# LayerNorm from per-tile statistics, joined with the stage that reads it, in a graph and feed-forward kernel

## The chip, the core and the metric

The kernel runs on one core of a Trainium2 chip. A core has five engines that work side by side, each with an instruction queue of its own: TensorE (PE) multiplies matrices, VectorE (DVE), ScalarE (ACT) and GpSimd (POOL) work on elements, SyncE (SP) issues transfers. Data lies in SBUF (128 partitions), matrix products land in PSUM, in 8 banks; inputs and large tables lie in the chip's HBM and are moved by DMA. Engines wait for each other by semaphores. The metric is the time of one execution on the device in microseconds (us), the median of several runs.

## What is computed

3125 nodes with 256 features each (x) pass four stages, each with a residual sum: a graph attention layer, an attention over 64 learned slices, a two-layer graph network with a feed-forward part, and a mixture of four experts behind a router that is itself a graph attention. Cut to what matters here, the LayerNorms and what reads them:

```python
def _layernorm(x, axis=-1, eps=1e-05):
    m = jnp.mean(x, axis=axis, keepdims=True)
    v = jnp.var(x, axis=axis, keepdims=True)
    return (x - m) / jnp.sqrt(v + eps)

x = x + graph_attention(_layernorm(x))            # 53125 edges, 8 heads of 32
x = x + slice_attention(_layernorm(x))            # 8 heads of 64
h = _layernorm(x)
for l in range(2):                                # the same edges
    h = _layer_norm(attention(h, l) @ Wo[l] + h, ln_g[l], ln_b[l])   # * g + b
x = x + relu(h @ w1 + b1) @ w2 + b2               # 256 -> 1024 -> 256
h = _layernorm(x)
x = x + experts(h, router(h))                     # 4 experts, 256 -> 512 -> 256, exact gelu
```

The stages are named here instead of written out; each LayerNorm is over the 256 features of a node.

## The kernel before

The 3125 rows are 25 tiles (T) of 125 rows (P), held in SBUF as [125, 25, 256] in float32: X is the residual stream, H (Hs, Hin, Hout, Hlast) a normalized copy. One such array has 3.2 MB. While an edge stage of the graph network runs, H is parked in HBM.

The program is a row of blocks. `run_block` gives each engine its part of one or more phases, written in order; at a block's end all engines meet at a barrier, and the semaphores are cleared. Within a block an engine works through its phases in the order in which they are given. In the order of time:

- sorting the edges of both graphs (to 1036 us), loading X;
- norm, `table_phase` (per tile: transpose on PE, copy on ACT, two products, two evacuations on DVE, one store of a table row block), `edge_phase` (gathers rows of the table per edge), `mix_phase`;
- norm, `slice_phase`, `token_phase`, `spread_phase`;
- norm, park, and twice: unpark, `table_phase`, `edge_phase`, `mix_phase`, norm with gamma and beta, park; then unpark and `ffn_phase` with Relu;
- norm, `route_table_phase`, `route_phase`, `gate_phase`, `ffn_phase` with Gelu over four experts, and the store.

`norm_phase` (L121) works on all 25 tiles at a time: a sum over the features on DVE (L156), subtraction of the mean (L137), a Square on ACT into a scratch array (L185), its sum on DVE (L164), a square root on ACT (L187), the reciprocal (L168), the multiplication (L142), and with gamma and beta two more passes (L147). POOL takes the last 8 tiles of the passes L137, L142 and L147, DVE the other 17.

`park_phase` (L2083) writes H to HBM, `unpark_phase` (L2095) reads it back, each in two transfers (112 and 13 partitions) and a block of its own; `mix_phase` also reads the parked rows as its residual (L1106). `table_phase` knows an argument `park` that writes H behind the table's stores; the kernel before doesn't use it.

Weights are loaded by the first instructions of SP in the block that uses them, and PE, mostly DVE and ACT too, wait for all of them before their first instruction. `slice_phase` and `ffn_phase` let POOL copy five tiles at a time into a staging buffer (`stage_rows`, L1166), from which PE transposes (L198).

Of the kernel before, what the change touches and what calls it, by code (L numbers as in the profile page):

```python
# [15 lines left out]
P = 125  # L16
T = N // P
D = 256
# [102 lines left out]
def norm_phase(nc, c, ctx, tag, x, h, scratch, gamma=None, beta=None, shared=True):  # L121


    parts = ((0, 9), (9, 17), (17, T))
    own = parts[:2] if shared else parts
    st = sb(nc, ctx, f"stats{tag}", [P, 3, T])
    gb = sb(nc, ctx, f"gb{tag}", [P, 2, D]) if gamma is not None else None
    (total, centred, centred_pool, squared, summed, scaled, root, recip, out, out_pool, gin) = (
        c.sem(f"{v}{tag}") for v in ("ln_total", "ln_cent", "ln_centp", "ln_sq", "ln_sum", "ln_scale", "ln_root",
                                     "ln_recip", "ln_out", "ln_outp", "ln_gb"))  # L130
    steps = 1 if gamma is None else 3

    def wide(row, lo, hi):
        return st[:, row, lo:hi].unsqueeze(2).to_broadcast([P, hi - lo, D])

    def centre(eng, lo, hi, done):
        eng.tensor_tensor(h[:, lo:hi, :], x[:, lo:hi, :], wide(1, lo, hi), ALU.subtract).then_inc(done, 1)  # L137

    def finish(eng, lo, hi, done):

        eng.wait_ge(recip, 1)
        eng.tensor_tensor(h[:, lo:hi, :], h[:, lo:hi, :], wide(2, lo, hi), ALU.mult).then_inc(done, 1)  # L142
        if gamma is not None:
            eng.wait_ge(gin, 32)
            for k, op in ((0, ALU.mult), (1, ALU.add)):
                eng.wait_ge(done, k + 1)
                eng.tensor_tensor(h[:, lo:hi, :], h[:, lo:hi, :],  # L147
                                  gb[:, k, :].unsqueeze(1).to_broadcast([P, hi - lo, D]), op).then_inc(done, 1)

    def sync(sp):  # L150
        if gamma is not None:
            sp.dma_start(gb[:, 0, :], rows(gamma, P)).then_inc(gin, 16)
            sp.dma_start(gb[:, 1, :], rows(beta, P)).then_inc(gin, 16)

    def vector(dve):
# [4 lines left out]
        for lo, hi in own:  # L160
            centre(dve, lo, hi, centred)
# [17 lines left out]
    def scalar(act):  # L179
        for i, (lo, hi) in enumerate(parts):  # L180
            if i < len(own):
                act.wait_ge(centred, i + 1)
            else:
                act.wait_ge(centred_pool, 1)
# [2085 lines left out]
```

## Time and profile before

| what | us |
|---|---|
| median of 3 runs (lowest, highest) | 5867.71 (5867.38, 5873.51) |
| the profiled execution, its own time | 5875.64 |
| its span, from first to last instruction | 5873.9 |
| busy: PE, DVE, POOL, ACT | 4137.2 (70%), 3884.8 (66%), 2027.0 (35%), 1355.3 (23%) |
| mean granted clock of TensorE | 0.737 of full speed |

The span begins a little after the measured time and ends a little before it; the 1.7 us between them are not in the trace. The shares are means over stages that have different limits, so they say little about a stage of 50 us. For such a stage one reads when its first and its last instruction start, and who was busy in between. A granted clock of 0.50 means that TensorE was at the lower of its two levels (1.2 GHz, full speed is 2.4 GHz), which the trace shows where it has been idle.

### The profile page before, as it was taken

What the parts mean: (1) busy time and instruction counts of PE and PEld (TensorE: products, weight loads), DVE (VectorE), ACT (ScalarE), POOL (GpSimd) and SP (SyncE); (2) the same over time, 40 slices, a digit from 0 to 9 for tenths busy, and PEclk for the clock granted to TensorE, in tenths of its full rate; (3) what the DMA queues carried; (4) which work ended last, traced back from release to release, by engine and by line L of the source; (5) the groups of instructions that cost most, each with busy time, mean ns of one, the idle gap of its engine ahead of it and who ended that gap; (6) DMA issues with size and microseconds to landing.
All of it is one profiled execution on the core that took longest, in us unless ns stands there. A gap on an engine that the chain in (4) does not pass through costs nothing. (4 is left out here: it accounts for less than half of the span.)

```text
span 5873.9 us, 67494 instructions
## 1 busy us (share of the span) xinstructions
PE 4137.2 (70%) x16628; PEld 2889.5 (49%) x16628; DVE 3884.8 (66%) x7602; ACT 1355.3 (23%) x5316; POOL 2027.0 (35%) x1980
## 2 busy tenths in 40 slices
PE   3776366578787658478788755787777385777698
PEld 3443343245555346345555533555554264666476
DVE  8899898388888845458888863888886322333222
ACT  0332132122222122022222211222221122222122
POOL 0000000166556310236656521656552205774000
PEclk9767566777777778687777767777777695555899
DMA  0210110265555400145555624555554200100100
GB/s 22 70 61 27 37 65 21 74 170 157 156 153 158 88 11 0 49 129 158 157 152 157 154 50 126 161 153 161 152 155 91 61 0 8 10 9 6 33 0 22
DMA packets 184893, 503.17 MB, mean 86 GB/s; under 512 B 48565, under 2 KB 69440, under 8 KB 183555
## 3 DMA queue, kind: packets, MB, share of 16 engines
q0 software_dynamic: 128512, 387.54, 24.6%
q1 hardware_dynamic: 56043, 111.68, 6.4%
q8 instruction: 143, 2.34, 0.2%
q14 instruction: 195, 1.60, 0.1%
HBM read 466.06 MB, written 33.00 MB: 85 GB/s over the span
## 5 line engine op out<-in xcount | busy, mean ns | idle before, releaser
L838 POOL DMA_INDIRECT G_x<-table,idx x1464 | 1489.2, 1017 | 1271.8 <-PE bank L863 632.0
L863 PE MATMUL bank<-G_x,E_x 128*125 128x264 f32 x2928 | 1041.2, 491 | 176.2 <-DVE agg L993 170.2
L863 PEld LDWEIGHTS bank<-G_x,E_x 128*125 128x125 f32 x2928 | 690.9, 243 | 418.9 <-issue 260.9
L855 PE MATMUL bank<-ktab,ET_x 125*128 x1464 | 608.9, 506 | 72.2 <-ACT ET_x L1051 31.6
L918 DVE TENSOR_TENSOR prod_x<-G_x,bank 128x512 f32<-128x512 f32 x732 | 497.2, 679 | 215.5 <-DMA G_x<-table,idx 190.0
L983 DVE TENSOR_TENSOR G_x<-G_x 128x512 f32<-128x512 f32 x732 | 497.9, 680 | 0.0
L925 DVE TENSOR_REDUCE score_x<-prod_x 128x16 f32<-128x512 f32 x732 | 493.6, 674 | 1.0
L1733 POOL DMA_INDIRECT G_r<-rtable,idx_f x356 | 365.7, 1027 | 151.6 <-issue 97.6
L1051 ACT COPY ET_x<-bank 125x128 f32<-125x128 f32 x732 | 191.8, 262 | 972.7 <-PE bank L848 961.9
L855 PEld LDWEIGHTS bank<-ktab,ET_x 125*128 125x128 f32 x1464 | 298.7, 253 | 148.0 <-issue 130.7
L993 DVE TENSOR_TENSOR agg<-agg,bank 125x264 f32 x732 | 302.9, 414 | 98.7 <-issue 76.9
L1034 ACT ACTIVATE away_x<-iota_d,negr 128x125 f32<-128x125 f32 x732 | 294.7, 403 | 23.7 <-PEq L88 23.4
L848 PE MATMUL bank<-ident,E_x 128*125 128x128 f32 x732 | 285.4, 390 | 17.0 <-ACT E_x L1040 12.0
L848 PEld LDWEIGHTS bank<-ident,E_x 128*125 128x125 f32 x732 | 177.9, 243 | 173.4 <-issue 127.9
L1261 DVE TENSOR_TENSOR plus_x<-bank,b_x 125x256 f32<-125x256 f32 x100 | 42.5, 425 | 291.4 <-PE bank L1233 291.4
L953 DVE TENSOR_TENSOR_SCAN fore_x<-pens_x,fore_x,bank 8x512 f32<-8x512 f32 x180 | 227.3, 1263 | 8.6 <-PE bank L871 5.4
L871 PE MATMUL bank<-ident,most_x 128*8 128x128 f32 x732 | 127.7, 333 | 149.5 <-DVE most_x L940 149.5
L1040 ACT ACTIVATE E_x<-away_x 128x125 f32<-128x125 f32 x732 | 217.1, 297 | 0.0
L606 ACT ACTIVATE junk_e<-bank,minus_e 125x125 f16<-125x125 f32 x425 | 147.8, 411 | 298.2 <-PE bank L640 298.1
L263 POOL IOTA loops<- 25x125 int32 x1 | 0.2, 234 | 603.2 <-POOLq L88 603.2
L963 DVE TENSOR_TENSOR_SCAN top_x<-pens_x,fore_x 8x1024 f32<-8x1024 f32 (+1 forms) x93 | 208.1, 2237 | 0.0
L1233 PE MATMUL bank<-w_x,mid_x 128*125 128x256 f32 x800 | 177.9, 381 | 12.4 <-ACT mid_x L1248 12.4
(520 smaller groups left out, 7274.2 us busy)
## 6 DMA issues: line engine op xcount, KB each, us to landing
G_x<-table,idx POOLq DMA_INDIRECT x1464, 3.6
table<-out_t SPq DMA_DIRECT2D x75, 224.0 KB
b_r_e<-edge_rows_e SPq DMA_DIRECT2D x21, 610.4 KB
b_code_e<-edge_rows_e SPq DMA_DIRECT2D x42, 273.4 KB
b_r_f<-edge_rows_f SPq DMA_DIRECT2D x14, 610.4 KB
b_code_f<-edge_rows_f SPq DMA_DIRECT2D x28, 273.4 KB
G_r<-rtable,idx_f POOLq DMA_INDIRECT x356, 2.4
Hin<-park SPq DMA_DIRECT2D x2, 2800.0 KB
```

Source lines behind the costliest of these rows:

```text
L838: pool.indirect_dma_start(G[:, n % RING, i, 0:ROW], None, table, bass.IndirectOffsetOnAxis(ap=idx[:, W * n + i:W * n + i + 1], axis=0)).th ...
L848: pe.transpose(et_bank[0:P, 0:128], E[:, n % ERING, :], ident[:, :]).then_inc(s_etm, 1)
L855: pe.matmul(kx[n % 2][:, 0:D], ET[:, n % 2, :], ktab[:, bass.ds(at, 1), :].rearrange("p o n -> p (o n)"), start=True, stop=True).then_inc( ...
L863: mm = pe.matmul(out_bank[n % 2][0:P, 0:ZC], E[:, n % ERING, :], G[:, n % RING, i, D:CELL], start=(i == 0), stop=(i == W - 1))
L918: dve.tensor_tensor(prod[:, n % 2, :, :], G[:, n % RING, :, 0:D], kx[n % 2][:, 0:D].unsqueeze(1).to_broadcast([128, W, D]), ALU.mult).then ...
L925: dve.tensor_reduce(score[:, (n // SB) % 2, n % SB, :, :], prod[:, n % 2, :, :].rearrange("p w (h d) -> p w h d", h=8), AX.X, ALU.add).the ...
L953: dve.tensor_tensor_scan(fore[:, j % 2, lo * 128:hi * 128], pens[:, j % 2, lo * 128:hi * 128], st_bank[i][0:8, 0:(hi - lo) * 128], start, ...
L983: dve.tensor_tensor(v, v, G[:, n % RING, :, ROW:CELL].unsqueeze(3).to_broadcast([128, W, 8, 32]), ALU.mult).then_inc(s_msg, 1)
L993: dve.tensor_tensor(row, row, out_bank[n % 2][0:P, 0:ZC], ALU.add).then_inc(s_agg, 1)
L1034: act.activation(away[:, n % 2, :], iota[:, 0:P], ACT.Abs, bias=negr[:, n:n + 1]).then_inc(s_abs, 1)
L1040: act.activation(E[:, n % ERING, :], away[:, n % 2, :], ACT.Relu, bias=1.0, scale=-1.0).then_inc(s_e, 1)
L1733: pool.indirect_dma_start(G[:, n, i, 0:RC], None, rtable, bass.IndirectOffsetOnAxis(ap=idx[:, W * n + i:W * n + i + 1], axis=0)).then_inc( ...
```

## The change

- **Statistics.** `norm_phase` becomes the class `Norm`. DVE runs one BN_STATS per tile (25 in all), which writes six values per row: count, mean and sum of squared deviations for each of two halves of the row's elements. Nine small operations on [125, 25] make the mean, the reciprocal of the deviation and minus their product; the square root among them is ACT's. Then each tile is normalized by one instruction: the 13 even tiles by DVE (`tensor_scalar`), the 12 odd ones by ACT (Identity with scale and bias). POOL has no part in it, and the scratch array is gone. Gamma and beta are applied by DVE alone, five tiles at a time.
- **One block.** Each norm shares a block with the stage that reads it; between the graph layers, and before the feed-forward part, the mix ahead of it too. `ready` makes the reader wait tile by tile: PE in the two table phases, POOL in the slice and the feed-forward phase, where it waits for all 25 tiles ahead of its first copy. SP issues the reader's weights at the block's start.
- **Parking.** H is still written to HBM, by `table_phase` itself, behind its table stores. It isn't read back for the table phases or for the feed-forward phase; `mix_phase` still reads it as its residual.
- **Weights of the experts.** They are loaded in the router table's block, by SP behind all else of that block, and SP waits until they have landed. In the expert phase nobody waits for them.

The diff, cut to its core (the removed `norm_phase`, `park_phase` and `unpark_phase` stand above in words):

```diff
+class Norm:
...
+    def ready(self, eng, t):
+        if self.gamma is not None:
+            eng.wait_ge(self.affine, 2 * (t // GT + 1))
+        elif t % 2:
+            eng.wait_ge(self.odd, t // 2 + 1)
+        else:
+            eng.wait_ge(self.even, t // 2 + 1)
...
+    def vector(self, dve):
+        six, st = self.six, self.st
+        then = in_order(dve, self.step)
+        for t in range(T):
+            dve.bn_stats(six[:, t, :], self.x[:, t, :]).then_inc(self.seen, 1)
+        dve.wait_ge(self.seen, T)
+        then(dve.tensor_tensor(st[:, 0, :], six[:, :, 1], six[:, :, 4], ALU.subtract))
...
+        dve.wait_ge(self.root, 1)
+        then(dve.reciprocal(st[:, 2, :], st[:, 3, :]))
+        then(dve.scalar_tensor_tensor(out=st[:, 0, :], in0=st[:, 1, :], scalar=-1.0, in1=st[:, 2, :], op0=ALU.mult, op1=ALU.mult))
+        for t in range(0, T, 2):
+            dve.tensor_scalar(self.h[:, t, :], self.x[:, t, :], st[:, 1, t:t + 1], st[:, 2, t:t + 1], ALU.subtract,
+                              ALU.mult).then_inc(self.even, 1)
+        if self.gamma is not None:
+            dve.wait_ge(self.gin, 32)
+            for g in range(G):
+                hi = GT * (g + 1)
+                dve.wait_ge(self.even, (hi + 1) // 2)
+                dve.wait_ge(self.odd, hi // 2)
+                v = self.h[:, GT * g:hi, :]
+                for k, op in ((0, ALU.mult), (1, ALU.add)):
+                    if k:
+                        dve.wait_ge(self.affine, 2 * g + 1)
+                    dve.tensor_tensor(v, v, self.gb[:, k, :].unsqueeze(1).to_broadcast([P, GT, D]), op).then_inc(self.affine, 1)
+
+    def scalar(self, act):
+        act.wait_ge(self.step, 5)
+        act.activation(self.st[:, 3, :], self.st[:, 0, :], ACT.Sqrt).then_inc(self.root, 1)
+        act.wait_ge(self.step, 9)
+        for t in range(1, T, 2):
+            act.activation(self.h[:, t, :], self.x[:, t, :], ACT.Identity, bias=self.st[:, 0, t:t + 1],
+                           scale=self.st[:, 2, t:t + 1]).then_inc(self.odd, 1)
...
@@ table_phase and route_table_phase, tensor @@
         def turn(t):
+            ready(pe, t)
...
@@ slice_phase and ffn_phase, gpsimd @@
+        for t in range(T):
+            ready(pool, t)
...
+class FfnWeights:
...
+    def landed(self, eng):
+        eng.wait_ge(self.loaded, 64 * self.E)
+
+    def ahead(self):
+        def sync(sp):
+            self.sync(sp)
+            self.landed(sp)
...
@@ ffn_phase, tensor, scalar and vector @@
-        pe.wait_ge(win, 64 * E)
+        if ready is not None:
+            weights.landed(pe)
...
@@ program @@
+                run_block(nc, c, norm.phase(), tables(e, 0, H, norm))
+            layer(1, ktab, agg)
...
+                run_block(nc, c, mixed(e, 0, H), norm.phase(), tables(e, 1, H, norm))
+            layer(2, ktab, agg)
...
+                run_block(nc, c, mixed(e, 1, H), norm.phase(), dict(sync=weights.sync),
+                          ffn_phase(nc, c, e, "_d", H, X, weights, ACT.Relu, None, ident, bank, norm.ready))
...
+                    run_block(nc, c, norm.phase(), route_table_phase(nc, c, f, H, a, rtable, adst, ident, bank, norm.ready),
+                              weights.ahead())
```

How the instructions stand now. DVE between graph layers 1 and 2, before (L1124 is the mix's residual sum, scr_n the scratch array of squares, gbn gamma and beta, out_t the table's rows; the branches are a block's end and the next one's start):

```order
L1124 TENSOR_TENSOR Hout<-Hout,bank 125x256 x25
L30 UNCONDITIONAL_BRANCH
L43 UNCONDITIONAL_BRANCH
L156 TENSOR_REDUCE statsn<-Hout 125x25
...
L137 TENSOR_TENSOR Hout<-Hout,statsn 125x2304
L137 TENSOR_TENSOR Hout<-Hout,statsn 125x2048
L164 TENSOR_REDUCE statsn<-scr_n 125x9
L164 TENSOR_REDUCE statsn<-scr_n 125x8 x2
...
L168 RECIPROCAL statsn<-statsn 125x25
L142 TENSOR_TENSOR Hout<-Hout,statsn 125x4352
L147 TENSOR_TENSOR Hout<-Hout,gbn 125x4352 x2
...
L772 COPY out_t<-bank 125x512
```
and in the changed kernel (sixn holds the BN_STATS results):

```order
L1120 TENSOR_TENSOR H<-H,bank 125x256 x25
L152 BN_STATS sixn<-H 125x6 x25
L154 TENSOR_TENSOR statsn<-sixn 125x25
L155 SCALAR_TENSOR_TENSOR statsn<-statsn 125x25
...
L162 RECIPROCAL statsn<-statsn 125x25
L163 SCALAR_TENSOR_TENSOR statsn<-statsn 125x25
L165 TENSOR_SCALAR H<-H,statsn 125x256 x13
L177 TENSOR_TENSOR H<-H,gbn 125x1280 x10
L768 COPY out_t<-bank 125x512
```
The block's end between residual sum and statistics is gone, and so are the one between the norm and the table's first copy and the wait for ACT's squares; 25 + 9 + 13 + 10 instructions stand in the place of 12.

SP from layer 1's mix to layer 2's table, before (wo_m is the mix's weight, w_t and wk_t the table's):

```order
L1103 DMA wo_m<-in_L_gnn_Wo 128x2x256
L1106 DMA Hout<-park 112x6400
L1106 DMA Hout<-park 13x6400
...
L152 DMA gbn<-in_L_gnn_ln_g 125x256
L153 DMA gbn<-in_L_gnn_ln_b 125x256
...
L2089 DMA park<-Hout 112x6400
L2089 DMA park<-Hout 13x6400
...
L2101 DMA Hin<-park 112x6400
L2101 DMA Hin<-park 13x6400
...
L711 DMA w_t<-in_L_gnn_Wk 128x2x256
L711 DMA w_t<-in_L_gnn_Wv 128x2x256
L712 DMA wk_t<-in_L_gnn_Wq 128x2x256
```
and in the changed kernel, first the same place (the end of the table's stores, with pens_x of the edge stage behind it, follows after):

```order
L1099 DMA wo_m<-in_L_gnn_Wo 128x2x256
L1102 DMA H<-park 112x6400
L1102 DMA H<-park 13x6400
L145 DMA gbn<-in_L_gnn_ln_g 125x256
L146 DMA gbn<-in_L_gnn_ln_b 125x256
L706 DMA w_t<-in_L_gnn_Wk 128x2x256
L706 DMA w_t<-in_L_gnn_Wv 128x2x256
L707 DMA wk_t<-in_L_gnn_Wq 128x2x256
L714 DMA table<-out_t 112x512
```
The second place, at the end of layer 1's table:

```order
L714 DMA table<-out_t 112x512
L714 DMA table<-out_t 13x512
L717 DMA park<-H 112x6400
L717 DMA park<-H 13x6400
L30 UNCONDITIONAL_BRANCH
L31 UNCONDITIONAL_BRANCH
L827 DMA pens_x<-pen 8x1025 x30
```
The table's weights moved to a place behind the parked rows and ahead of the mix's end, one of the two transfers of parked rows back is gone, and the write to `park` stands between the last table store and the block's end.

SP from the router table (rtable) to the expert weights (w_x, b_x), before:

```order
L1639 DMA rtable<-own_r 112x25x20
L1639 DMA rtable<-own_r 13x25x20
L30 UNCONDITIONAL_BRANCH
L31 UNCONDITIONAL_BRANCH
L1725 DMA pens_r<-pen_f 4x1025 x22
...
L1996 DMA vec_g<-in_L_ffn_b_gat 125x16
...
L30 UNCONDITIONAL_BRANCH
L31 UNCONDITIONAL_BRANCH
L1195 DMA w_x<-in_L_ffn_W 128x2x512
L1196 DMA w_x<-in_L_ffn_W 128x4x256
L1198 DMA b_x<-in_L_ffn_b 128x4x1
L1199 DMA b_x<-in_L_ffn_b 125x256
```
and in the changed kernel:

```order
L1663 DMA rtable<-own_r 112x25x20
L1663 DMA rtable<-own_r 13x25x20
L1187 DMA w_x<-in_L_ffn_W 128x2x512
L1188 DMA w_x<-in_L_ffn_W 128x4x256
L1190 DMA b_x<-in_L_ffn_b 128x4x1
L1191 DMA b_x<-in_L_ffn_b 125x256
...
L30 UNCONDITIONAL_BRANCH
L31 UNCONDITIONAL_BRANCH
L1750 DMA pens_r<-pen_f 4x1025 x22
```
The 16 transfers of the experts' weights moved from the last block to the router table's, behind its stores.

## Rows read from the trace of the kernel before

**Rows 1.** Busy time by stretch: window, length; PE, PEld, DVE, ACT, POOL; PEclk, DMA share, GB/s.

```profile
1055.70:1098.25 42.55, 0.72 (x4) 0.71 (x4) 27.49 (x11) 7.34 (x5) 14.08 (x2) 0.50 0.10 28
2048.48:2099.50 51.02, 0.00 (x0) 0.00 (x1) 27.20 (x10) 7.34 (x5) 16.00 (x8) 0.50 0.10 31
2436.55:2504.98 68.43, 0.71 (x4) 0.71 (x4) 27.20 (x10) 7.34 (x5) 14.08 (x2) 0.50 0.38 105
3483.62:3574.74 91.12, 4.14 (x9) 2.22 (x10) 43.97 (x13) 8.07 (x7) 31.66 (x4) 0.53 0.29 82
4551.86:4642.29 90.43, 0.00 (x0) 0.00 (x1) 43.98 (x13) 7.34 (x5) 33.43 (x9) 0.51 0.33 98
4832.43:4868.47 36.04, 0.71 (x4) 0.71 (x4) 27.20 (x10) 6.06 (x4) 14.09 (x2) 0.51 0.01 1
5463.79:5487.41 23.62, 0.00 (x0) 0.00 (x0) 0.00 (x0) 0.00 (x0) 1.77 (x5) 0.50 0.75 200
```
**Rows 2.** Timeline: start us, us, engine, line, operation, tiles, count; 991 and 2620 us.

```profile
991.33 0.39 DVE L549 TENSOR_SCALAR first_f<-first_f 125x25 f32<-125x25 f32 x2
...
2619.96 0.68 DVE L983 TENSOR_TENSOR G_x<-G_x 128x512 f32<-128x512 f32 x1
...
2620.56 0.68 DVE L925 TENSOR_REDUCE score_x<-prod_x 128x16 f32<-128x512 f32 x1
```
**Rows 3.** Timeline of the norm before graph layer 1, park and unpark.

```profile
2436.55 6.82 DVE L156 TENSOR_REDUCE statsh<-X 125x25 f32<-125x6400 f32 x1 [0.93 <-PEq L88]
...
2443.62 8.17 DVE L137 TENSOR_TENSOR H<-X,statsh 125x2304 f32<-125x2304 f32 x2
...
2459.49 4.69 DVE L142 TENSOR_TENSOR H<-H,statsh 125x4352 f32<-125x4352 f32 x1
...
2468.56 0.76 SPq L2089 DMA_DIRECT2D park<-H  x2
...
2482.01 0.74 SPq L2101 DMA_DIRECT2D Hin<-park  x2
...
2499.76 0.40 SPq L711 DMA_DIRECT2D w_t<-in_L_gnn_Wk  x1
...
2504.98 0.37 ACT L757 COPY ht_t<-bank 128x250 f32<-128x250 f32 x1 [45.87 <-PE bank L732]
```
**Rows 4.** Groups by line and form: shapes, count, busy us, mean ns, idle us before.

```profile
L963 DVE TENSOR_TENSOR_SCAN top_x<-pens_x,fore_x 8x1024 f32<-8x1024 f32 x90 | 204.5, 2272 | 0.0
...
L1117 DVE TENSOR_TENSOR agg<-agg,rz_m 125x1280 f32<-125x1280 f32 x15 | 22.4, 1493 | 0.5
...
L1114 DVE RECIPROCAL rz_m<-rz_m 125x200 f32<-125x200 f32 x3 | 4.2, 1403 | 0.1
...
L557 DVE TENSOR_SCALAR hot_e<-step_iota_e,first_e 125x128 f32<-125x128 f32 x25 | 8.6, 342 | 0.0
...
L1248 ACT ACTIVATE mid_x<-bank,b_x 128x375 f32<-128x375 f32 x80 | 45.9, 574 | 209.9 <-PE bank L1222 209.9
```
**Rows 5.** Timeline: the slice stage's start, and the end of layer 1's table.

```profile
2080.50 0.40 SPq L1306 DMA_DIRECT2D wfx<-in_L_ffn_W_fx  x1
...
2080.66 1.77 POOL L1166 COPY hs_s<-Hs 125x256 f32<-125x256 f32 x5
...
2099.50 2.35 PE L198 MATMUL bank<-ident,hs_s 125*128 125x125 f32 x10 [70.77 <-DMA wsl<-in_L_ffn_W_slice]
...
2576.04 0.69 DVE L772 COPY out_t<-bank 125x512 f32<-125x512 f32 x1 [1.29 <-PE bank L744]
...
2579.89 0.60 SPq L831 DMA_DIRECT2D pens_x<-pen  x2
...
2579.91 0.69 ACT L1034 ACTIVATE away_x<-iota_d,negr 128x125 f32<-128x125 f32 x2 [7.80 <-PEq L88]
```
**Rows 6.** Timeline of DVE in layer 1's mix and the norm behind it.

```profile
3455.36 0.75 DVE L1124 TENSOR_TENSOR Hout<-Hout,bank 125x256 f32<-125x256 f32 x2 [7.86 <-DMA Hout<-park]
...
3512.76 16.80 DVE L147 TENSOR_TENSOR Hout<-Hout,gbn 125x4352 f32<-125x4352 f32 x2
```

More of the change, by code:

```diff
@@ L117, in setup_phase @@
     return dict(gpsimd=gpsimd)
[L121 to L155, printed above, removed]
-        dve.tensor_reduce(st[:, 0, :], x[:, :, :], AX.X, ALU.add).then_inc(total, 1)
-        dve.wait_ge(total, 1)
-        dve.tensor_scalar(st[:, 1, :], st[:, 0, :], 1.0 / D, None, ALU.mult).then_inc(total, 1)
-        dve.wait_ge(total, 2)
-        for lo, hi in own:
-            centre(dve, lo, hi, centred)
-        for i, (lo, hi) in enumerate(parts):
-            dve.wait_ge(squared, i + 1)
-            dve.tensor_reduce(st[:, 0, lo:hi], scratch[:, lo:hi, :], AX.X, ALU.add).then_inc(summed, 1)
-        dve.wait_ge(summed, 3)
-        dve.tensor_scalar(st[:, 2, :], st[:, 0, :], 1.0 / D, LN_EPS, ALU.mult, ALU.add).then_inc(scaled, 1)
-        dve.wait_ge(root, 1)
-        dve.reciprocal(st[:, 2, :], st[:, 0, :]).then_inc(recip, 1)
-        finish(dve, 0, own[-1][1], out)
-        dve.wait_ge(out, steps)
-    def gpsimd(pool):
-        if shared:
-            pool.wait_ge(total, 2)
-            centre(pool, *parts[2], centred_pool)
-            finish(pool, *parts[2], out_pool)
-            pool.wait_ge(out_pool, steps)
[L179 to L184, printed above, removed]
-            act.activation(scratch[:, lo:hi, :], h[:, lo:hi, :], ACT.Square).then_inc(squared, 1)
-        act.wait_ge(scaled, 1)
-        act.activation(st[:, 0, :], st[:, 2, :], ACT.Sqrt).then_inc(root, 1)
-    return dict(sync=sync, vector=vector, scalar=scalar, gpsimd=gpsimd), (out, steps)
@@ L1188, in ffn_phase @@
     plus = sb(nc, ctx, f"plus{tag}", [P, 2, D])
[L1189 to L1190 removed]
+    (staged, turned, ht_ok, up_mm, up_out, down_mm, down_b, down_out) = (
+        c.sem(f"{v}{tag}") for v in ("f_stage", "f_turn", "f_ht", "f_up", "f_mid", "f_down", "f_plus", "f_x"))
     U = 2 * M
[L1193 to L1199 removed]
     def gpsimd(pool):
@@ L1238, in scalar @@
     def scalar(act):
-        act.wait_ge(win, 64 * E)
+        if ready is not None:
+            weights.landed(act)
         def group(g):
@@ L1252, in vector @@
     def vector(dve):
-        dve.wait_ge(win, 64 * E)
+        if ready is not None:
+            weights.landed(dve)
         def group(g):
@@ L1279, with slice_phase @@
 SM = SI // 128
[L1282 removed]
+def slice_phase(nc, c, ctx, tag, h, a, swt, token, norm, ident, ones, bank, ready):
     wfx = sb(nc, ctx, "wfx", [128, KD, SI])
@@ L1321, in group @@
             stage_rows(pool, g, h, hs, turned, staged)
+        for t in range(T):
+            ready(pool, t)
         peeled(pool, G, group)
```

139 lines of the change are left out of this document (70 added, 69 removed).

## The prediction, written before the change was run

> **What bounds the kernel now.** I read three views in this order. First the timeline of one LayerNorm, to see what a stage without TensorE work looks like. Then the busy time by stretch, for every stretch that the change touches. Last the timeline where such a stretch begins and ends.
>
> The kernel is a row of blocks with a barrier between them, so each block's longest engine adds to the end. [rows 1] shows seven stretches, from the first instruction of a norm (or the last one ahead of it that the change joins on) to the first instruction of the stage behind that cannot start earlier. They are 403.2 us together, 6.9% of the profiled time, and TensorE works 6.3 us in them. Nothing else runs beside them, so a microsecond off such a stretch is a microsecond off the end. The rest (sorting, edges, feed-forward) is untouched, and I leave it at its time.
>
> **The new norm, priced once.** Three parts follow each other on VectorE (DVE).
> - 25 BN_STATS of 256 columns. No row shows this operation. A reduction of 512 columns takes 0.68 us [rows 2] and one of 6400 takes 6.82 us [rows 3], so about 1.04 ns a column and 0.147 us fixed: 0.41 us for 256 columns. Instructions that don't wait for each other start 0.60 us apart though they last 0.68 [rows 2], so 0.08 us overlaps and the pitch is 0.334 us. 25 of them make 8.4 us, and the last one's tail 0.1: 8.5 us. Bounds: a scan over 1024 columns takes 2.27 us [rows 4], or 2.2 ns a column, which gives 0.71 us, a pitch of 0.63 and 15.8 us; at two columns a cycle the pitch would be 0.20 and the part 5.1 us. I take one column a cycle, since the statistics read one operand once, as the reduction does.
> - Nine small operations on 25 columns, each waiting for the one before. Two such take 0.39 us [rows 2], 0.21 each; with a two-operand form, the reciprocal and ScalarE's (ACT's) square root between them I take 2.2 us (bounds 1.9 to 3). The table load of the square root no longer follows a Square; it is done at the block's start, under BN_STATS.
> - Normalizing: 13 tiles on DVE, 12 on ACT, side by side. DVE: 128 columns with two scalars from memory take 0.342 us [rows 4]; 128 more columns cost at most 0.13, less 0.08 of overlap: 0.33 to 0.40 each, at most 5.2 us. ACT: 125 columns with a bias from memory run at a pitch of 0.29 us (two in 0.69) [rows 5], 375 columns take 0.574 [rows 4]; for 256 I take 0.40, so 4.9 us. Both end about 4.9 us after the start (bounds 3.5 to 6.5).
>
> So the plain norm takes 8.5 + 2.2 + 4.9 = 15.6 us, and with a first copy behind it 15.9. The reading stage gains little from reading tile by tile: its PSUM evacuations stand on ACT and DVE behind all the normalizing, so only the first two tiles' transposes are hidden.
>
> With gamma and beta, DVE adds ten operations of 1280 columns, each waiting for its partner. One takes 1.493 us [rows 4]; with 0.035 to the next, 15.3 us, so 31.2 us. The upper bound is the rate of [rows 6]: two operations of 4352 columns took 16.8 us, so 1280 columns would take 2.5 us and the part 25. I don't take it, because POOL worked on the same rows at the time there; in [rows 3] two plain subtractions of 4352 columns in all took 8.17 us while POOL ran, and one multiplication of 4352 columns took 4.69. The Trainium skill, "SBUF — State Buffer", section on the shared port pair, calls this an exclusive lock between DVE and GpSimd, not a slower rate. By it the lower price holds as POOL has no norm work left; by the rate alone the sum would be 20 us worse, 5663.
>
> **The sites** (old stretch from [rows 1], less the new one):
> - First norm, graph layer 0: 42.55 - 15.9 = 26.7. Its six weight and bias loads start with the block; layer 1's three need 5 us before its first copy (2499.76 to 2504.98) [rows 3], so six end before the norm does.
> - Before the slice stage: here the weights become the bound. Their 15 transfers are issued from 2080.50 and the last has landed at 2099.50 [rows 5], 19.0 us. The norm and POOL's five staging copies of 1.77 us [rows 5] end at 15.6 + 1.8 = 17.4. So 51.02 - 19.0 = 32.0.
> - Before layer 1: 68.43 - 15.9 = 52.5. The parked copy is no longer read back, but still written, now at the end of SyncE's (SP's) list, behind the last table store and waited for. Today the write and its barrier take 2482.01 - 2468.56 = 13.45 us [rows 3]. The next block starts 3.16 us after the last output copy's end (2576.73 to 2579.89) [rows 5]; it will start 0.7 + 13.45 after it. That gives back 11.0, leaving 41.5.
> - Between layers 1 and 2: 91.12 - 31.3 - 11.0 = 48.8. DVE runs from the residual add into BN_STATS without a barrier.
> - Before the feed-forward: 90.43 - (31.3 + 1.8 for POOL's copies) = 57.3. No park follows. The 2 MB of weights are issued at the block's start and land long before.
> - Before the router table: 36.04 - 15.9 = 20.1.
> - The experts' weights: -1.9. "Early" is not hidden here. SP issues them behind the router table's stores and behind the wait for these, and the block waits until they have landed; no other engine has work left. What took 23.62 us after 5463.79 [rows 1] now takes the same before the route stage, and the expert stage still has POOL's copies, 1.9 us with the start of TensorE.
>
> Sum: 26.7 + 32.0 + 41.5 + 48.8 + 57.3 + 20.1 - 1.9 = 224.5 us. The profiled execution took 5875.6 (its span and 1.7 around it), so it would take 5651.1. It was 7.9 above the median of the runs, 5867.7; from the median the forecast is **5643 us**, 3.8% faster.
>
> **New waits.** In the two joined blocks behind the edge layers, weights are queued behind the 3.2 MB of parked rows that DVE waits for: it sat 7.86 us until 3455.36 [rows 6]. If the transfers share the engines instead of following each other, that wait grows. Reading 3.2 MB took 17.75 us with its barrier (2482.01 to 2499.76) [rows 3], 5 us a MB, so 0.8 MB adds at most 4 and 2.1 MB at most 10.5. I take zero, as the rows were issued first, and keep 14 for the range. TensorE's clock: the granted clock is 0.50 to 0.53 in all these stretches (1.2 GHz, the lower level, nearly throughout) [rows 1], and the stage behind still starts after such an idle time, so I price no change.
>
> **Rivals.**
> 1. BN_STATS costs like a scan, 0.63 us a piece. Five sites lose 7.4 and the slice site 5.8 (its weights cover 1.6): 43 us, 5686. For it: it keeps running state. Against: one pass, one operand. 0.10.
> 2. Small tiles don't overlap: the whole 0.41 counts, 0.08 x 25 = 2.0 at five sites, 0.4 at the slice site: 10 us, 5653. For it: these instructions write six values each at their end. Against: the pitch in [rows 2]. 0.15, inside my range. The Trainium skill, "VectorE: DVE Perf Modes", section on the TRN2 errata, speaks for this: a fixed latency is paid per instruction, so many small tiles pay it many times, and it advises 512 elements or more, where these have 256.
> 3. The weights share the engines with the parked rows: 14 us, 5657. For: nothing forbids it. Against: issue order. 0.10.
> 4. Slower than before. BN_STATS iterates per column as the reciprocal does: 1.403 us for 200 columns [rows 4], 6.3 ns a column. One such pass gives a pitch of 1.68 us and costs 200 us: 5843, still faster. It decides from 1.92 us a piece, where the time is 0.2% above before; two such passes (mean and squares), a pitch of 3.3 us, give some 6085. Against: nothing in a mean needs a division per column. 0.01.
> 5. The change doesn't do what it says: the experts' weights are covered after all. If SP's stores landed while DVE still computed, and the route stage did not have to wait, 21.7 more would go: 5621. Against: the order of SP's list and the wait at its end. 0.02.
> 6. Part of the gain is given back behind the norms, as the edge layers start in another state of clock and memory: some 30 us, 5673. No row speaks for it. 0.05.
>
> **How the numbers follow.** The forecast as it stands has 0.57, with normalizing, small operations and the exact pitch each off by a little over six sites (from 17 less at two columns a cycle to 20 more). Rivals 2 and 3 lie close by. The range takes in the low bound of BN_STATS, 5626, with a few us of slack, and rival 1 at 5686: 5620 to 5688. Outside are rival 4, and worse mixtures of 1, 3 and 6. A measurement of this kernel tells about 0.2%, 12 us. Faster by more than that has 0.98; within it 0.01, for an iterating BN_STATS near its turning point or a norm that is no quicker for another reason; slower 0.01.
>
> **What would show it right or wrong.** BN_STATS 0.34 us apart, the last one 8.5 us after the first. The first output copy of each table some 16 us after the first BN_STATS, 31 with gamma. The slice stage's first transpose waiting for the last weight, 19 us after the block began, and not for POOL. Between the last output copy of layers 1 and 2 and the first gather some 14 us, in which only the park transfer runs. Behind the router table some 24 us in which nothing but weights move, and the expert stage starting 2 us into its block. The wait for the parked rows no longer than 8 us. The forecast is wrong if BN_STATS takes over 0.6 us, if the wait for the parked rows grows by more than 5, or if the edge layers change their length.

## The result, and the profile after

| what | before | after |
|---|---|---|
| median of 8 runs (lowest, highest), us | 5874.03 (5867.38, 5877.19) | 5648.73 (5644.38, 5656.28) |
| the profiled execution and its span, us | 5875.64, 5873.9 | 5647.21, 5645.5 |
| busy us: PE, DVE, POOL, ACT | 4137.2, 3884.8, 2027.0, 1355.3 | 4133.3, 3801.9, 1908.1, 1355.4 |

The changed kernel takes 0.962 of the time before (95% interval 0.961 to 0.9631): 225.3 us less by the medians, 228.4 by the two profiled executions. The forecast was 224.5 less and 5643; the range held. The absolute time lies 5.7 us above the forecast because the forecast set out from 5867.7, the median of three runs of the kernel before, and its eight runs have 5874.0.

These rows are the counterpart of [rows 1], the busy time by stretch in the changed kernel: the six norms with what joins them, the end of layer 1's table, the time behind the router table, and the start of the expert stage. Columns as in [rows 1].

```profile
1056.36:1072.73 16.37, 1.06 (x4) 0.70 (x4) 14.60 (x48) 7.39 (x15) 0.00 (x0) 0.50 0.23 73
2023.22:2042.48 19.26, 0.00 (x0) 0.00 (x0) 14.39 (x47) 7.47 (x14) 1.94 (x6) 0.50 0.27 83
2378.29:2394.66 16.37, 1.06 (x4) 0.71 (x4) 14.40 (x47) 7.39 (x15) 0.00 (x0) 0.56 0.16 49
3383.57:3412.88 29.31, 9.47 (x24) 5.25 (x24) 28.79 (x57) 7.70 (x17) 0.00 (x0) 0.65 0.00 0
4399.82:4431.65 31.83, 0.00 (x0) 0.03 (x1) 28.87 (x57) 6.23 (x13) 1.77 (x5) 0.57 0.00 0
4621.96:4638.32 16.36, 1.06 (x4) 0.71 (x4) 14.39 (x47) 6.13 (x13) 0.00 (x0) 0.53 0.02 2
2467.49:2481.96 14.47, 0.14 (x1) 0.00 (x0) 0.43 (x2) 0.00 (x0) 0.00 (x0) 0.67 0.73 239
4668.56:4699.18 30.62, 0.00 (x0) 0.00 (x0) 1.14 (x2) 0.00 (x0) 0.00 (x0) 0.50 0.63 162
5256.38:5258.20 1.82, 0.00 (x0) 0.00 (x1) 0.00 (x0) 0.00 (x0) 1.77 (x5) 0.50 0.00 0
```

In the three plain norms ahead of a table DVE is busy 14.4 to 14.6 of 16.37 us: nearly all of such a stretch is DVE's own work. The end of layer 1's table and the time behind the router table are the opposite: DMA is busy for 0.73 and 0.63 of the time and DVE for 0.4 and 1.1 us, and hardly anything else works. These two are what the change leaves on the table. The last row, the start of the expert stage, holds GpSimd's five copies (1.77 us) and no transfer.

One plain norm, by the timeline (the counterpart of [rows 3]; start, us, engine, line, operation, tiles, shapes, count, and in brackets how long the engine had been idle and what ended that):

```profile
2378.25 1.28 ACT L181 ACT_TABLE_LOAD   x1 [61.61 <-PEq L88]
2378.29 8.27 DVE L152 BATCH_NORM_STATS2 sixh<-X 125x6 f32<-125x256 f32 x25 [0.93 <-PEq L88]
...
2388.74 6.01 ACT L184 ACTIVATE H<-X,statsh 125x256 f32<-125x256 f32 x12 [0.80 <-DVE statsh L163]
2388.74 4.29 DVE L165 TENSOR_SCALAR H<-X,statsh 125x256 f32<-125x256 f32 x13
...
2389.30 1.06 PE L728 MATMUL bank<-ident,H 125*128 125x125 f32 x4 [12.97 <-DVE H L165]
2394.66 0.60 ACT L753 COPY ht_t<-bank 128x250 f32<-128x250 f32 x2
```

The profile calls BN_STATS BATCH_NORM_STATS2. DVE is through at 2393.03, ACT at 2394.75, and the first copy for the table (L753) follows ACT's last normalized tile without idle time: ACT, not DVE, ends the plain norm. The norm between layers 1 and 2, and below it three groups by line and form (busy us, mean ns of one, idle before), to set against the two prices of [rows 4] and [rows 6]:

```profile
3383.12 0.42 DVE L1120 TENSOR_TENSOR H<-H,bank 125x256 f32<-125x256 f32 x1 [0.44 <-PE bank L1142]
3383.57 8.27 DVE L152 BATCH_NORM_STATS2 sixn<-H 125x6 f32<-125x256 f32 x25
...
3398.23 14.73 DVE L177 TENSOR_TENSOR H<-H,gbn 125x1280 f32<-125x1280 f32 x10
3401.39 1.06 PE L728 MATMUL bank<-ident,H 125*128 125x125 f32 x4 [18.31 <-DVE H L177]
...
3412.88 0.68 DVE L768 COPY out_t<-bank 125x512 f32<-125x512 f32 x1
```
```profile
L177 DVE TENSOR_TENSOR H<-H,gbn 125x1280 f32<-125x1280 f32 x20 | 29.1, 1489 | 0.3
...
L184 ACT ACTIVATE H<-H,statsn 125x256 f32<-125x256 f32 x24 | 12.0, 587 | 1.6 <-DVE statsn L163 1.6
L165 DVE TENSOR_SCALAR H<-H,statsn 125x256 f32<-125x256 f32 x26 | 8.6, 410 | 0.1
```

The slice stage's start, the table's end and the router's end (the counterpart of [rows 5]), and the wait for the parked rows (of [rows 6]), all from the timeline:

```profile
2039.93 1.77 POOL L1162 COPY hs_s<-Hs 125x256 f32<-125x256 f32 x5 [16.54 <-ACT Hs L184]
2042.48 1.96 PEld L193 LDWEIGHTS bank<-ident,hs_s 125*128 125x128 f32 x10 [39.85 <-DMA wsl<-in_L_ffn_W_slice]
...
2466.80 0.69 DVE L768 COPY out_t<-bank 125x512 f32<-125x512 f32 x1 [1.29 <-PE bank L740]
2468.31 0.80 SPq L717 DMA_DIRECT2D park<-H  x2
2481.96 0.60 SPq L827 DMA_DIRECT2D pens_x<-pen  x2
...
3356.41 0.75 DVE L1120 TENSOR_TENSOR H<-H,bank 125x256 f32<-125x256 f32 x2 [9.15 <-DMA H<-park]
...
4668.56 2.81 SPq L1663 DMA_DIRECT2D rtable<-own_r  x2
...
4675.43 0.39 SPq L1187 DMA_DIRECT2D w_x<-in_L_ffn_W  x1
...
4699.18 0.61 SPq L1750 DMA_DIRECT2D pens_r<-pen_f  x2
```

TensorE's first instruction in the slice stage waits for the last weight (wsl, 2042.48), while GpSimd's copies ended at 2041.70: there are 0.8 us of room on that side. The park is written in the 14.47 us between the last output copy and the next block (2467.49 to 2481.96), in which the engines all but rest. The experts' weights start at 4675.43, only when the table's stores have landed, and hold the barrier until 4699.18.

### The profile page after: what moved, and what is told of

Same layout as the page of the kernel before. It is cut to its first block and busy times, and to the rows that moved or that the text cites. A ratio compares the mean times of both kernels' runs of the same rounds, so it can differ in the third digit from the quotient of the medians.

```text
span 5645.5 us, 67535 instructions
## 1 busy us (share of the span) xinstructions
PE 4133.3 (73%) x16628; PEld 2888.7 (51%) x16628; DVE 3801.9 (67%) x7840; ACT 1355.4 (24%) x5370; POOL 1908.1 (34%) x1964
```

## The experiments

Nine kernels. Six go out from the changed kernel, one from e4, and two (e6, e8) from the kernel before. Each median stands against the changed kernel's 5648.7 unless said otherwise, and the ratio against the kernel before on the same chip. The chips differ little: the kernel before has 5874.0 beside the changed kernel, 5873.1 on the chip of e1 to e4 and 5873.5 on that of e5 to e8. Where the profiled execution lies far from the median, the difference of the two spans is given too.

### e1: the experts' weights first in SyncE's list

```diff
             sp.dma_start(att[:, i, :], rows(a[v].rearrange("h e -> (h e)"), P)).then_inc(win, 16)
+        early.sync(sp)
         sp.wait_ge(step, 2)
...
         sp.wait_ge(kept, 32)
+        early.landed(sp)
```

> Edit of the changed kernel: the experts' weights are issued by SyncE at the head of the router table's block, right behind that table's own weights, instead of behind its stores; the wait for them stays at the end. Theory: what costs there is the place in SyncE's list, 23.2 us between the table's last store and the route stage (30.62 us now, 7.44 in the kernel before). Issued early, 16 transfers that needed about 24 us run beside the norm (16.4 us) and the table's 50 us of work, so the gap falls back to about 7.4: 23 us less than the changed kernel, about 5626. Rival A: the bytes compete with the table's own three weights, which TensorE needs before its first transpose; then the table starts up to 8 us late and 15 us are left of the gain, 5634. Rival B: the gap comes from the wait's own form or from the barrier, not from the place: no change, 5649.

Measured: 5624.4 (5624.1 to 5629.0), 24.3 us less (22.9 by the spans); ratio 0.9577 (0.9561 to 0.9593). Its timeline, from the router table's store to the route stage's first transfer:

```profile
4669.27 2.82 SPq L1664 DMA_DIRECT2D rtable<-own_r  x2
...
4676.57 0.60 SPq L1752 DMA_DIRECT2D pens_r<-pen_f  x2
```

30.62 us have become 7.30. The table's first copy still came 16.38 us after its first BN_STATS (16.36 before the edit), so the bytes took nothing from the table's own weights. Theory confirmed, both rivals out: of "loaded early", only the place in the list counted.

### e2: the rows parked in five pieces

```diff
+            if park is not None and t % GT == 0:
+                ready(sp, t + GT - 1)
+                ready(sp, t + GT - 2)
+                for r0, r1 in DMA_ROWS:
+                    sp.dma_start(park[r0:r1, t * D:(t + GT) * D], h[r0:r1, t:t + GT, :].rearrange("p t d -> p (t d)")).then_inc(parked, 16)
         if park is not None:
-            for r0, r1 in DMA_ROWS:
-                sp.dma_start(park[r0:r1], h[r0:r1, :, :].rearrange("p t d -> p (t d)")).then_inc(parked, 16)
-            sp.wait_ge(parked, 32)
+            sp.wait_ge(parked, 32 * G)
```

> Edit of the changed kernel: the graph layers' rows are parked in five pieces of five tiles, issued by SyncE among the table's stores as each group of five tiles is normalized, instead of in one piece behind the last store; the wait for all pieces stays at the end. Theory: the 14.47 us between the end of the last output copy and the next block's start (3.16 in the kernel before) are the write itself, alone at the end. In pieces it lies beside 70 us of table work; the last piece is 0.64 MB and is issued four stores before the end, so the gap falls to 3 to 4 us: two times 11 us less, about 5626. Rival A: the stores of the table and the pieces share the queues and the copies wait for free output buffers: the table gets 5 us longer each time, 5636. Rival B: the writing in pieces has worse descriptors (1280 columns a row instead of 6400) and SyncE is held up by its issues for 7 us a piece, so the stores run late and nothing is gained, 5649.

Measured: 5624.5 (5623.4 to 5628.0), 24.2 us less (19.3 by the spans, as the profiled execution was the slowest of the four); ratio 0.9574 (0.9558 to 0.959). The end of layer 1's table in the timeline:

```profile
2468.45 0.69 DVE L771 COPY out_t<-bank 125x512 f32<-125x512 f32 x1 [1.29 <-PE bank L743]
...
2472.42 0.60 SPq L830 DMA_DIRECT2D pens_x<-pen  x2
```

The gap is 2472.42 - 2469.14 = 3.28 us (14.47 before the edit), 3.34 behind the second table (14.53): 22.4 us for the two. From the first output copy to the last one's end the table takes 67.9 us (2401.21 to 2469.14), in the changed kernel 68.6 (2398.87 to 2467.49), at a DMA rate of 138 against 90 GB/s; layer 2's takes 67.1 against 66.5. The writing is hidden, and neither rival showed.

### e3: every statistics instruction twice

```diff
             dve.bn_stats(six[:, t, :], self.x[:, t, :]).then_inc(self.seen, 1)
-        dve.wait_ge(self.seen, T)
+            dve.bn_stats(self.again[:, t, :], self.x[:, t, :]).then_inc(self.seen, 1)
+        dve.wait_ge(self.seen, 2 * T)
```

> Edit of the changed kernel: every BN_STATS is issued twice, the second into a spare array that nobody reads (added work, nothing left out). Theory: the part costs 25 times a pitch of 0.33 us, 8.3 us, and lies on the path at every site. Five sites get 8.3 us longer; the slice site, where the weights land last and the norm with POOL's copies has about 0.8 us of room, gets 7.5 us longer: 49 us more, about 5698. Rival: at the sites behind a mix or at a block's start part of it hides beside the loads that are waited for anyway (the table's weights, 5 us): then 25 us or less is added, 5674. If the instruction paid its whole 0.41 us each time, it would be 60 us more, 5709.

Measured: 5695.3 (5692.2 to 5696.3), 46.5 us more (48.0 by the spans); ratio 0.9694 (0.9678 to 0.971). Busy time by stretch, the first norm and the slice site:

```profile
1056.14:1080.68 24.54, 1.06 (x4) 0.71 (x4) 22.76 (x73) 7.39 (x15) 0.00 (x0) 0.50 0.16 48
2030.77:2057.55 26.78, 0.00 (x0) 0.03 (x1) 23.76 (x77) 7.47 (x14) 1.92 (x6) 0.50 0.20 60
```

The plain site grew by 8.17 us, or 0.327 a piece, the slice site by 7.52: the 0.8 us of room that the weights leave there is in the time too. All six stretches together grew by 48.3. The instruction costs its pitch and not its 0.41 us of length, and it lies on the path at every site.

### e4: the readers wait for all tiles

```diff
-            eng.wait_ge(self.affine, 2 * (t // GT + 1))
-        elif t % 2:
-            eng.wait_ge(self.odd, t // 2 + 1)
+            eng.wait_ge(self.affine, 2 * G)
         else:
-            eng.wait_ge(self.even, t // 2 + 1)
+            eng.wait_ge(self.odd, T // 2)
+            eng.wait_ge(self.even, T // 2 + 1)
```

> Edit of the changed kernel: the reader waits for all 25 normalized tiles before its first, instead of tile by tile. Theory: reading tile by tile gives little, since the evacuations stand behind all the normalizing on ACT and DVE; only the first two tiles' transposes lie beside it. At the three plain table sites about 0.8 us is added, between layers 1 and 2 (where ten operations with gamma and beta follow one another) 2 to 5 us, at the slice and feed-forward sites nothing, as POOL waits for the last tile there anyway: 5 to 8 us more in all, about 5655. Rival: the joined reading hides a good part of the norm (a third of the 5 to 15 us of normalizing and gamma at four sites), so that taking it away costs 15 us or more, 5664 and above.

Measured: 5659.7 (5653.5 to 5663.2), 11.0 us more (9.5 by the spans); ratio 0.9635 (0.9619 to 0.9651). The first norm, the slice site and the one between layers 1 and 2, and then the slice site's timeline:

```profile
1055.30:1072.55 17.25, 0.69 (x4) 0.70 (x4) 14.59 (x48) 7.48 (x15) 0.00 (x0) 0.50 0.23 68
2025.68:2046.21 20.53, 0.00 (x0) 0.03 (x1) 15.81 (x52) 7.48 (x14) 1.93 (x6) 0.50 0.26 78
3388.33:3422.78 34.45, 4.88 (x9) 2.45 (x10) 28.86 (x58) 6.96 (x15) 0.00 (x0) 0.57 0.00 0
```
```profile
2036.14 6.00 ACT L183 ACTIVATE Hs<-X,statss 125x256 f32<-125x256 f32 x12 [0.80 <-DVE statss L162]
...
2044.31 1.76 POOL L1161 COPY hs_s<-Hs 125x256 f32<-125x256 f32 x5 [18.45 <-issue]
```

Plain sites: 0.88 us more, three times, as expected. Between the layers: 5.1 us more to the first output copy and 6.7 to the fourth, as in the changed kernel two tiles are already multiplied by then. So reading tile by tile is worth some 9 us of the 225, most of it between the layers. The surprise is in the other two sites, 1.3 and 0.6 us longer (32.41 against 31.83 at the feed-forward) where I expected nothing. GpSimd's first copy starts at 2044.31, 2.17 us after ACT's last tile (2036.14 + 6.00), and the profile names "issue" ahead of it, no engine. The slice's weights had landed by 2044.73, and TensorE started at 2046.21, behind the copies. At the feed-forward site the copy starts 1.13 us after DVE's last operation. e9 is for this.

### e9: one pair of waits on GpSimd instead of 25

```diff
-            for t in range(T):
-                ready(pool, t)
+            ready(pool, 0)
```

> Edit of the kernel of e4 (readers wait for all tiles): GpSimd executes one pair of waits ahead of its first copy instead of 25 pairs that all wait for the same values. It tells why e4 lost 1.3 us at the slice site and 0.6 us at the feed-forward site, where nothing was expected. Theory: a wait that is already satisfied still takes GpSimd some 0.04 us; 50 of them stood between the last normalized tile and the first copy (2.17 us in e4, at the feed-forward 1.1 us for 25). With one pair the first copy starts 0.2 to 0.3 us after the last tile, the slice site is bound by its weights again, 19.3 us instead of 20.5, and the feed-forward site falls from 32.4 to some 31.5. Rival: the delay is the copies' own start (another engine's port, or the memset of wsl ahead of them): it stays at 2.2 us and both sites keep their length.

Measured, one execution: 5657.6, a span of 5655.8 against e4's 5655.0. One execution can't tell 1 us, and it ran on a chip where the kernel before took 5881.1; so the time neither confirms nor excludes anything here. The timeline tells it:

```profile
2037.06 6.01 ACT L183 ACTIVATE Hs<-X,statss 125x256 f32<-125x256 f32 x12 [0.80 <-DVE statss L162]
...
2043.13 1.76 POOL L1161 COPY hs_s<-Hs 125x256 f32<-125x256 f32 x5 [16.36 <-ACT Hs L183]
2046.77 1.33 PEld L192 LDWEIGHTS bank<-ident,hs_s 125*128 125x128 f32 x7 [40.76 <-DMA wsl<-in_L_ffn_W_slice]
```

The copy starts 0.06 us after ACT's last tile and the releaser is ACT again, so the 2.17 us were the 50 waits. The feed-forward site fell from 32.41 to 31.36 us, its copy again 0.06 us behind the last operation. That is less than the changed kernel's own 31.83, where the copy starts 0.51 us late, most likely by the waits that are left behind DVE's last operation. The slice site is bound by its weights again, but these needed 20.17 us this time (19.26 in the changed kernel, 19.62 in e2, about 19.1 in e4): here the expectation of 19.3 missed, and why the same loads differ by 1 us stays open.

### e5: every norm in a block of its own again

```diff
-                run_block(nc, c, norm.phase(), tables(e, 0, H, norm))
+                run_block(nc, c, norm.phase())
+                run_block(nc, c, tables(e, 0, H, norm))
...
-                run_block(nc, c, mixed(e, 0, H), norm.phase(), tables(e, 1, H, norm))
+                run_block(nc, c, mixed(e, 0, H))
+                run_block(nc, c, norm.phase())
+                run_block(nc, c, tables(e, 1, H, norm))
```
(and so at the other four sites; the readers' tile-by-tile waits go with it)

> Edit of the changed kernel: every norm and both mixes stand in a block of their own again, ahead of their reader's; statistics, parking without a return and the experts' weights stay as changed. Theory: joining the blocks hides the reader's weights and the barrier behind the norm. At the table sites the weights and the start of the first copy need about 7 us behind the norm, with the router's somewhat more; at the slice site the 19 us of weights lie behind the norm instead of beside it, 17 us more; at the feed-forward about 6 to 15, as its 2 MB are only issued then. Mix and norm apart add 2 us twice. Together about 60 us more than the changed kernel, 5708. Rival: the weights were hardly waited for outside the slice site, so 17 plus seven barriers of 1.8 us, 30 us, 5679.

Measured: 5710.3 (5704.7 to 5714.5), 61.5 us more (67.2 by the spans, as the profiled execution was the slowest of the four); ratio 0.9719 (0.9704 to 0.9733). The first norm, the slice site and the norm before layer 1:

```profile
1056.72:1085.10 28.38, 0.72 (x4) 0.71 (x4) 14.68 (x48) 7.47 (x14) 0.00 (x0) 0.50 0.14 42
2036.97:2074.20 37.23, 0.00 (x1) 0.00 (x1) 14.40 (x47) 7.47 (x14) 1.92 (x6) 0.50 0.15 43
2411.77:2434.16 22.39, 0.71 (x4) 0.71 (x4) 14.39 (x47) 7.48 (x14) 0.00 (x0) 0.54 0.12 36
```

Against the changed kernel these are 12.0, 18.0 and 6.0 us more. The 6.0 is a barrier and three weights, the 12.0 has six loads behind the barrier, the 18.0 fifteen. The other three grew by 10.9 (between the layers), 8.1 (feed-forward) and 4.8 us (router table), and each of the two barriers between mix and norm adds 0.9: 61.7 in all. The reading tile by tile, which e4 priced at 9 us, is a part of it. The rival (17 us and some barriers) is out.

### e6: the kernel before with the new norm alone

```diff
-                nrm, _ = norm_phase(nc, c, e, "0", X, H, sb(nc, e, "scr_0", [P, T, D]))
-                run_block(nc, c, nrm)
+                run_block(nc, c, Norm(nc, c, e, "0", X, H).phase())
```
(and so at the other five sites; park, unpark and all weights as before)

> Edit of the kernel before: only the norm itself is replaced (BN_STATS per tile, DVE and ACT alternating), in its own block as before; park and unpark in their own blocks, weights where they were. Theory: the old norm took 31.4 us plain (2436.55 to 2467.8 or so) and the new one takes 15.6; with gamma and beta 48 against 31. That is 15 to 16 us at six sites, 98 us in all: 5775. What is left between this and the changed kernel (126 us) then comes from joining blocks (60) and from the rows no longer read back (66). Rival: the joined blocks and the parking bring most of the gain and the statistics little, because the old norm's passes already overlapped on three engines: 50 us, 5823.

Measured: 5780.1 (5778.8 to 5788.7) against 5873.5 before, 93.3 us less; ratio 0.9846 (0.983 to 0.9861). With e5 this splits the whole change: **93 us are the norm itself, 70 the rows no longer read back** (e6 to e5; the 1.4 us that the experts' weights lose, see the table below, are taken off in it), **61 the joined blocks** (e5 to the changed kernel). The theory's 98 was 5 too high. The six stretches show where: the four plain ones shrank by 13.6, 13.8, 14.8 and 14.9 us instead of 15.8, 6 us in all, of which ACT's 6.0 us for 12 tiles, in place of the 4.9 that I had put in, make 4.4; the first two fall another 1.1 us short each, which no run explains. The two with gamma and beta, in which ACT's tiles lie beside DVE's work, shrank by 18.6 and 19.0 instead of 17. For two of them, the one before layer 1 (68.43 in [rows 1]) and the one between the layers (89.7 in the kernel before, counted from the first statistics instruction):

```profile
2408.48:2462.16 53.68, 0.71 (x4) 0.71 (x4) 14.39 (x47) 7.48 (x14) 0.00 (x0) 0.51 0.48 134
3442.75:3513.92 71.17, 4.91 (x9) 2.44 (x10) 28.87 (x57) 8.21 (x16) 0.00 (x0) 0.53 0.37 105
```

### e8: the kernel before without GpSimd's share

```diff
-def norm_phase(nc, c, ctx, tag, x, h, scratch, gamma=None, beta=None, shared=True):
+def norm_phase(nc, c, ctx, tag, x, h, scratch, gamma=None, beta=None, shared=False):
```

> Edit of the kernel before: its norm runs on DVE and ACT alone, GpSimd's last eight tiles go to DVE (all passes 6400 columns instead of 4352 and 2048). It tells why gamma and beta cost 8.38 us for 4352 columns while GpSimd worked on the other 2048 in 8.79. Theory: the two take turns at the memory port, so that DVE's pass without GpSimd runs at its own rate of about 1.16 ns a column, 7.4 us for all 6400, 1.4 us less than the shared pass took for both; twice at two sites 5.6 us less. The multiplication of L142, 8.11 us on GpSimd, becomes about 6.9 on DVE: 1.2 us less at six sites; the subtraction 8.17 to about 7. Together 15 to 20 us less than the kernel before, about 5856. Rival: the gamma pass is slow by itself, 1.93 ns a column for a row that is broadcast over the tiles, and GpSimd's share was real help: 12.3 us a pass, 4 us more four times and 2 us more at the other passes, about 5895.

Measured: 5850.6 (5842.5 to 5857.1) against 5873.5, 22.9 us less; ratio 0.9961 (0.9945 to 0.9976): small, but clear of the noise, and the six stretches of the norms add up to 23.0 less. The norm between layers 1 and 2 by the timeline, first of the kernel before, then of this one:

```profile
3507.96 4.69 DVE L142 TENSOR_TENSOR Hout<-Hout,statsn 125x4352 f32<-125x4352 f32 x1
3508.01 8.11 POOL L142 TENSOR_TENSOR Hout<-Hout,statsn 125x2048 f32<-125x2048 f32 x1 [9.89 <-DVE statsn L168]
...
3516.26 17.65 POOL L147 TENSOR_TENSOR Hout<-Hout,gbn 125x2048 f32<-125x2048 f32 x2
```
```profile
3494.51 6.83 DVE L142 TENSOR_TENSOR Hout<-Hout,statsn 125x6400 f32<-125x6400 f32 x1
3501.45 13.68 DVE L147 TENSOR_TENSOR Hout<-Hout,gbn 125x6400 f32<-125x6400 f32 x2
```

Alone, DVE takes 6.83 us for all 6400 columns; together the two took 8.2 (L142) and 8.8 (L147). Taking turns explains each number. DVE's 4352 columns take 4.69 us, as in the first row, and GpSimd, which started 0.05 us later, ended 3.47 us after DVE's end. DVE's gamma pass then took 8.4 (16.80 for two, [rows 6]), about 4.7 of its own and 3.7 of waiting. The subtractions say the same: 8.17 us for two in [rows 3], and 6.96 for all three parts here. The Trainium skill, "SBUF — State Buffer", section "SBUF: two separate sides", says that DVE with two inputs in SBUF and GpSimd take the shared port pair for a whole instruction and the other is fully blocked. The trace agrees. The rival (the gamma pass slow by itself) is out: alone it takes 6.84 us, as the multiplication does. GpSimd's eight tiles were no help here but cost 23 us in all.

### e7: the three improvements together

e1 and e2 as above (only that each piece of the park now waits for each of its five tiles), and in the norms without gamma:

```diff
+        self.acts = [t for t in range(T) if (t % 2 if gamma is not None else t % 5 in (1, 3))]
+        self.dves = [t for t in range(T) if t not in self.acts]
...
-        for t in range(0, T, 2):
+        for t in self.dves:
...
-        for t in range(1, T, 2):
+        for t in self.acts:
```

> Edit of the changed kernel, three things at once: the experts' weights issued first in the router table's block (measured alone: 24 us less), the rows parked in five pieces (24 us less), and in the plain norms ACT takes 10 tiles and DVE 15 instead of 12 and 13, since ACT needed 6.0 us for its 12 (pitch 0.50) and DVE 4.3 for its 13 (0.33). Theory: the first two add up, as they lie in different stages: 48 us; the third brings 15 x 0.33 = 5.0 against 6.0, 1 us at three table sites and nothing at the slice site, where the weights land last: 3 us. Together 51 us less, about 5598. Rival: the balance brings nothing, since the first copies of the table wait for the first tiles' transposes and ACT is only one of two engines ahead of them: 5601. A rival for the sum: the pieces of the park and the earlier weights don't add up for a reason not seen, 5610.

Measured: **5601.2** (5593.9 to 5604.7), 47.5 us less than the changed kernel (46.0 by the spans); ratio 0.9535 (0.9522 to 0.9548). Its plain norm before layer 1:

```profile
2389.13 5.03 ACT L186 ACTIVATE H<-X,statsh 125x256 f32<-125x256 f32 x10 [0.80 <-DVE statsh L165]
2389.13 4.93 DVE L167 TENSOR_SCALAR H<-X,statsh 125x256 f32<-125x256 f32 x15
...
2394.07 0.61 ACT L758 COPY ht_t<-bank 128x250 f32<-128x250 f32 x2
```

ACT and DVE now end together, and the first copy comes 15.38 us after the first BN_STATS instead of 16.37, at all three table sites. So the balance does bring its 1 us locally. The slice site, bound by its weights, took 19.8 us. In the median the sum is 1 us short of e1 and e2 added (24.3 + 24.2 = 48.5), with runs that differ by 11 us: whether the 3 us arrive at the end stays open.

## Why the prediction was right

By its own steps; "new" is the length of the new stretch in us.

| site | saved, predicted | saved, measured | new, predicted and measured |
|---|---|---|---|
| first norm | 26.7 | 26.2 | 15.9, 16.4 |
| before the slice stage | 32.0 | 31.8 | 19.0, 19.3 |
| before layer 1, with the table's end | 41.5 | 40.8 | 15.9, 16.4; given back 11.0, 11.3 |
| between layers 1 and 2, with the table's end | 48.8 | 50.5 | 31.3, 29.3; given back 11.0, 11.3 |
| before the feed-forward | 57.3 | 58.6 | 33.1, 31.8 |
| before the router table | 20.1 | 19.7 | 15.9, 16.4 |
| the experts' weights | -1.9 | -1.4 | 23.2 added, 21.8 gone |

The measured column adds up to 226.2 of the 228.4 us between the two spans. The mechanism held at every site; that the sum came within 2 us is in part luck, as the plain sites and the experts' weights together missed by 1.3 us one way and the two sites with gamma and beta by 3.0 the other.

- **What bounds.** That everything outside the stretches would keep its time held within some 2 us a stage: from the first table copy of layer 0 to the next norm it was 950.2 us (1098.25 to 2048.48 in [rows 1]) and is 950.5 (1072.73 to 2023.22). Rival 6 (the edge layers start in another state) is out.
- **BN_STATS**: 8.27 us against 8.5, length 0.41 and pitch 0.33 as worked out from a reduction. Rivals 1 and 4 need 0.63 us or more a piece, and rival 2 the whole 0.41; e3, with 0.327 a piece, excludes all three in the time as well. On rival 2, the Trainium skill ("VectorE: DVE Perf Modes", the TRN2 errata) has a fixed latency paid per instruction. The trace shows a small one: 25 instructions of 256 columns take 8.27 us where one reduction of 6400, another operation, took 6.82, 0.06 us for each of the 24 more.
- **Normalizing** was the mis-sized term: I put ACT at 0.40 us a tile, from activations that take only their bias from memory, and it is 0.50 (6.01 for 12; one takes 0.587). Here the scale comes from memory too; no run varies that, so whether it is the reason stays open. That is 1.1 us a site, and makes each plain site half a microsecond longer than forecast. The rest is made up ahead of it, where normalizing starts 10.45 us after the first BN_STATS (2378.29 to 2388.74) and not 10.7, and behind it, where the first copy follows at once and not after 0.3 us. The table load of the square root lies under BN_STATS, as said (2378.25).
- **Gamma and beta**: 1489 ns an operation against 1493. The stretch came out 2 us shorter. About 0.9 of it is that the first group's multiplication starts before ACT is through with the later tiles (3398.23, 14.66 us after the first BN_STATS and not 15.6), as I had put the two one behind the other; the ten operations took 14.73 us and not 15.3, and the first copy follows at once. The choice between the two prices of [rows 4] and [rows 6] was the largest in the sum (20 us), and e8 shows its reason: the slow rate was GpSimd's turn.
- **What turns out late next**: the slice's weights (PE released by wsl at 2042.48, not by GpSimd), the park's write (14.47 us alone, predicted 14.15) and the experts' weights (30.62 in place of 7.44). All three were named, and e1 and e2 took away two of them. Rival 5 is out for the kernel as it is, and e1 is the kernel in which it would have been right.
- **New waits**: DVE sat 9.15 us for the parked rows instead of 7.86 [rows 6], 1.3 more, and 8.57 instead of 7.92 in layer 2's mix. In e5, where no weights stand behind the rows in the same block, the waits are 7.93 and 7.63: so the loads behind the rows share the engines a little. Rival 3's 14 us did not come. Its price was read a little low: 17.75 us for 3.2 MB are 5.5 us a MB and not 5, so the term kept for the range should have been 16 us.

Where it was loose: reading tile by tile was put at almost nothing, two tiles' transposes. e4 puts it at 9 us, 0.9 at each plain table and 6.7 between layers 1 and 2, where two tiles' products wait in PSUM while DVE still applies gamma.

## What to carry to other kernels

Price a new instruction from a row of the same engine that reads the same number of columns, with its pitch and not its length, and before using a slow rate from a shared stretch ask which other engine worked then. A transfer moved "early" gains only if it stands early in its queue: the same loads cost 23 us behind a store and a wait, and nothing ahead of them; a write at a block's end is hidden by cutting it into pieces among the stores. Leave GpSimd out of passes in which DVE reads two operands from SBUF: here its share cost 23 us.

## What the runs showed that I had not expected

- GpSimd and DVE on the same pass: 8.2 to 8.8 us for 6400 columns together, 6.83 for DVE alone; removing GpSimd's share made the kernel before 22.9 us faster.
- Satisfied waits are not free on GpSimd: 50 of them took 2.1 us (2.17 in e4, 0.06 in e9), 0.04 us each, and 25 took 1.1 at the feed-forward site (1.13 and 0.06).
- ACT normalizes 256 columns at a pitch of 0.50 us, DVE at 0.33. A split by halves is not a balance (e7: 10 and 15 tiles end together, 1 us earlier).
- Writing 3.2 MB beside a table stage that stores 6.4 MB cost the stage next to nothing (67.9 against 68.6 us in layer 1, 67.1 against 66.5 in layer 2).
